# Mixture-of-experts rows added to the output by indirect DMA instead of gathered and added at the end

**Profile.** How to read it: one execution, slowest core, us unless ns; L and a number is a source line. 1 busy time by engine, 2 the same in 40 slices (tenths; PEclk the granted TensorE clock), 3 DMA queues, 4 the chain that set the end, 5 groups by cost and what they waited for, 6 DMA issues and landing times.

```text
span 300.6 us, 5404 instructions
## 1 busy us (share of the span) xinstructions
PE 238.7 (79%) x1341; PEld 178.0 (59%) x1342; DVE 155.8 (52%) x592; ACT 131.3 (44%) x228; POOL 107.0 (36%) x129
## 2 busy tenths in 40 slices
PE   6667887888879787887959995279999999999700
PEld 6245543544645462454549984178888889888600
DVE  5669164554546445764815694115445455455316
ACT  3470547496353344673433451124544545445200
POOL 6226023362205430732533465512323323333310
PEclk9756889799995988776687999859999999999965
DMA  7700380053000100101110112211111111111048
GB/s 204 291 0 1 80 272 1 0 172 118 4 8 28 35 11 9 44 9 38 44 46 21 44 52 75 88 35 38 45 46 47 37 44 38 40 44 35 19 145 274
DMA packets 19835, 19.41 MB, mean 65 GB/s; under 512 B 2866, under 2 KB 16503, under 8 KB 19814
## 3 DMA queue, kind: packets, MB, share of 16 engines
q1 hardware_dynamic: 16704, 14.66, 16.4%
q0 software_dynamic: 2272, 4.24, 4.3%
q10 hardware_dynamic: 838, 0.25, 0.4%
HBM read 12.60 MB, written 6.73 MB: 64 GB/s over the span
## 4 chain that ended last, share of the span: by engine, by line
PE 59%; DVE 16%; issue 8%; ACT 4%; another core or an unknown queue 4%; SPq 3%; DMA 3%; POOL 2%; POOLq 0%; ACTq 0%; DVEq 0%
PE work L591 12%; PE st L569 6%; PE opv L579 6%; PE st L570 6%; PE st L571 6%; PE opv L664 5%; PE work L638 3%; PE st L654 3%; PE work L541 2%; DVE nmx L950 2%; PE work L683 2%; PE work L695 2%; PE work L574 2%; SPq L365 1%
## 5 line engine op out<-in xcount | busy, mean ns | idle before, releaser
L501 POOL DMA_INDIRECT yr<-xb,ridx x39 | 38.4, 986 | 80.5 <-DVE xb L881 79.2
L732 ACT ACTIVATE qt<-st 128x512 f32<-128x512 f32 x39 | 23.3, 598 | 52.2 <-PE st L571 39.6
L591 PE MATMUL work<-wd_s,xnT 128*128 x312 | 43.2, 283 | 3.0 <-DVE xb L881 3.0
L481 POOL DMA_INDIRECT xg<-xs,row x32 | 32.7, 1021 | 34.6 <-DVE row L1029 25.5
L591 PEld LDWEIGHTS work<-wd_s,xnT 128*128 128x128 f32 x312 | 39.6, 199 | 3.7 <-issue 3.7
L569 PE MATMUL st<-split,qs_odd 128*128 x78 | 35.8, 459 | 5.5 <-DVE qs_odd L869 4.1
L809 ACT ACTIVATE ex<-st 77x1024 f32<-77x1024 f32 x32 | 32.5, 1020 | 15.8 <-PE st L654 15.7
L869 DVE TENSOR_TENSOR qs_odd<-work,qs_odd 128x128 fp32r<-128x128 f32 x39 | 11.3, 291 | 53.4 <-ACT qs_odd L736 51.6
L950 DVE TENSOR_REDUCE nmx<-work 128x4 f32<-128x308 f32 x64 | 26.5, 472 | 18.9 <-PE work L638 18.9
L570 PE MATMUL st<-split,qs_odd 128*128 x78 | 32.2, 413 | 0.0
L571 PE MATMUL st<-split,qs_odd 128*128 x78 | 32.0, 410 | 0.0
(11 more groups left out here) (166 smaller groups left out, 387.0 us busy)
## 6 DMA issues: line engine op xcount, KB each, us to landing
wgu_s<-wgu_dram SPq DMA_DIRECT2D x8, 512.0 KB, 5.6
xb<-xg SPq DMA_DIRECT2D x39, 65.0 KB
wd_s<-wd_dram SPq DMA_DIRECT2D x8, 256.0 KB, 4.2
xs<-yr SPq DMA_DIRECT2D x4, 512.0 KB, 5.1
xb<-x_dram SPq DMA_DIRECT2D x4, 256.0 KB, 5.8
yr<-xb,ridx POOLq DMA_INDIRECT x39
xg<-padrow SPq DMA_DIRECT2D x8, 65.0 KB
xg<-xs,row POOLq DMA_INDIRECT x32
```

The source lines that it names most:

```text
L481: pool.indirect_dma_start(out=xg, out_offset=bass.IndirectOffsetOnAxis(ap=row[:, t, k:k + 1], axis=0), in_=xs[:, t, k, :], in_offset=None) ...
L501: pool.indirect_dma_start(out=yr, out_offset=bass.IndirectOffsetOnAxis(ap=ridx[:, slot:slot + 1], axis=0), in_=ysb[:, slot, :], in_offset= ...
L591: last = nc.tensor.matmul(work[1][:, 0:D], hT[:, c % 2, P * n:P * n + P], wd_s[:, bass.ds(down_e, 1), D * n:D * n + D].rearrange("p a n -> ...
L732: nc.scalar.activation(sg[:, c % 2, :], st[:, c % 2, :], ACT.Silu).then_inc(s_silu, 1)
```

**Starting point.**

- median of 3 runs: 300.94 us (297.95 to 301.07)
- profiled execution: 302.42 us, span 300.6 us
- TensorE matmul: 238.7 us busy, 79% of the span
- VectorE: 155.8 us, 52%
- ScalarE: 131.3 us, 44%
- GpSimd: 107.0 us, 36%
- tile scatters (L501): 39, of 986 ns on GpSimd
- mean granted TensorE clock: 0.86

**Computes.**

```python
x = x + xattn(layernorm(x), ctx, Wq, bq, Wkv, bkv, Wo, bo)   # x: (4, 512, 128), 16 heads, 77 keys
x = x + moe(layernorm(x), gate_w, wg, wu, wd)                # 8 experts, inner width 512

def moe(x, gate_w, wg, wu, wd):
    logits = x_flat @ gate_w.T
    top_v, top_i = top_k(logits, 2)
    probs = softmax(top_v)
    combine = einsum("tk,tke->et", probs, one_hot(top_i, 8))
    for e in range(8):
        hidden = silu(x_flat @ wg[e].T) * (x_flat @ wu[e].T)
        acc = acc + combine[e][:, None] * (hidden @ wd[e].T)
    return acc
```

**Patch.** The expert's rows go straight to the output. The rows' indices now name tokens. x2 is stored to the output from the attention on, batch by batch; a phase's first scatter waits for the stores of its batches. Each scatter adds to the output in DRAM, and waits until the one before it has landed, since a token's two rows can lie in neighbouring tiles. `yr`, its loads, the additions and the final stores are gone.

```diff
--- before.py
+++ after.py
@@ -31,7 +31,7 @@
 TILES = B * L * TOPK // P + E - 1
 DUMMY = TILES - B * L * TOPK // P
 ROWW = D + 2
-RET = B * L * TOPK
+TOKENS = B * L
 LAST = TILES - 1
 BEFORE = 5
 STAGED = 4
@@ -49,7 +49,7 @@
 
 def xattn_moe(nc, x, ctxT, wq, bq, stack, wk, wv, wo, bo, gateT, wgu, wd, low, out):
     xg = nc.dram_tensor("xg", (E * SPAN + DUMMY * P, ROWW), F32, kind="Internal").ap()
-    yr = nc.dram_tensor("yr", (RET + P, D), F32, kind="Internal").ap()
+    out_rows = out.rearrange("b l d -> (b l) d")
 
     with ExitStack() as ctx:
         def sb(name, shape, dt=F32):
@@ -128,7 +128,6 @@
         xs = sb("xs", [P, NT, TOPK, ROWW])
         xn = xs[:, :, 0, 0:D].rearrange("p (b t) d -> p b t d", b=B)
 
-        yb = xs[:].rearrange("p t k w -> p (t k w)")[:, 0:NT * TOPK * D].rearrange("p (t k d) -> p t k d", k=TOPK, d=D)
         x2T = sb("x2T", [D, L])
         lg = sb("lg", [P, LT, E])
         top = sb("top", [P, LT, 8])
@@ -198,17 +197,15 @@
         s_xs = sem("s_xs"); s_x2t = sem("s_x2t"); s_x2T = sem("s_x2T")
         s_g = sem("s_g"); s_lg = sem("s_lg"); s_gap = sem("s_gap"); s_gexp = sem("s_gexp"); s_prob = sem("s_prob")
         s_chosen = sem("s_chosen"); s_rk = sem("s_rk"); s_pos = sem("s_pos"); s_row = sem("s_row")
-        s_disp = [sem(f"s_disp{b}") for b in range(B)]; s_out = sem("s_out")
+        s_disp = [sem(f"s_disp{b}") for b in range(B)]; s_out = [sem(f"s_out{b}") for b in range(B)]
         s_warm = sem("s_warm"); s_pad = sem("s_pad"); s_padw = sem("s_padw"); s_tab = sem("s_tab")
         s_ld = [sem(f"s_ld{n}") for n in range(2)]
         s_meta = sem("s_meta")
         s_t = sem("s_t"); s_eT = sem("s_eT"); s_elo = sem("s_elo"); s_whi = sem("s_whi"); s_wlo = sem("s_wlo"); s_wlo2 = sem("s_wlo2"); s_gate = sem("s_gate"); s_up = sem("s_up")
         s_silu = sem("s_silu"); s_hid = sem("s_hid"); s_h = sem("s_h"); s_hT = sem("s_hT")
         s_d = sem("s_d"); s_y = sem("s_y")
-        s_ret = [sem(f"s_ret{n}") for n in range(YR)]
+        s_added = sem("s_added")
         s_ks3 = sem("s_ks3"); s_end = sem("s_end"); s_second = sem("s_second");
-        s_yb = [sem(f"s_yb{n}") for n in range(B)]
-        s_fin = sem("s_fin")
 
 
 
@@ -332,7 +329,13 @@
                 load_x(b)
             for e in range(STAGED):
                 load_wgu(e)
+            def store_x2(b):
+                sp.wait_ge(s_x2, b + 1)
+                sp.dma_start(out[b].rearrange("(t p) d -> p t d", p=P), x2[b]).then_inc(s_out[b], 16)
+
             for b in range(B):
+                if b >= 2:
+                    store_x2(b - 2)
                 sp.wait_ge(s_nm, b + 1)
                 for n in range(2):
                     sp.dma_start(qs[b % 2][ROW_MAX + n:P:32, :, :].bitcast(F32),
@@ -370,11 +373,14 @@
                     sp.wait_ge(s_x2, 1)
                     for b in range(PHASE_BATCHES[0]):
                         sp.wait_ge(s_disp[b], 16 * LT * TOPK)
+                    store_x2(2)
                 elif t == PHASE_AT[1]:
                     sp.wait_ge(s_tab, 2)
                     sp.wait_ge(s_disp[2], 16 * LT * TOPK)
                 elif t == PHASE_AT[2] - 5:
                     pads()
+                elif t == PHASE_AT[1] + 1:
+                    store_x2(3)
                 elif t == PHASE_AT[2]:
                     sp.wait_ge(s_tab, 3)
                     sp.wait_ge(s_disp[3], 16 * LT * TOPK)
@@ -384,15 +390,9 @@
                 for c in range(2):
                     load(2 * i + c, FIRST + c)
             load(LAST, LAST)
-            for n in range(YR):
-                sp.wait_ge(s_ret[n], 16 * ((TILES + YR - 1 - n) // YR))
+            sp.wait_ge(s_added, 16 * TILES)
             for b in range(B):
-                sp.dma_start(yb[:, LT * b:LT * b + LT].rearrange("p t k d -> p t (k d)"),
-                             yr[TOPK * L * b:TOPK * L * (b + 1), :].rearrange("(t p k) d -> p t (k d)", p=P, k=TOPK)).then_inc(s_yb[b], 16)
-            for b in range(B):
-                sp.wait_ge(s_fin, 2 * b + 2)
-                sp.dma_start(out[b].rearrange("(t p) d -> p t d", p=P), x2[b]).then_inc(s_out, 16)
-            sp.wait_ge(s_out, 16 * B)
+                sp.wait_ge(s_out[b], 16)
 
         @block.gpsimd
         def _(pool):
@@ -433,13 +433,13 @@
                       allow_small_or_imprecise_dtypes=True).then_inc(s_cst, 1)
             pool.iota(head[:], [[SPAN, E]], base=0, channel_multiplier=0,
                       allow_small_or_imprecise_dtypes=True).then_inc(s_cst, 1)
-            pool.iota(ret_row[:], [[TOPK * P, NT], [1, TOPK]], base=0, channel_multiplier=TOPK,
+            pool.iota(ret_row[:], [[P, NT], [0, TOPK]], base=0, channel_multiplier=1,
                       allow_small_or_imprecise_dtypes=True).then_inc(s_cst, 1)
             rstd_1(1)
             pool.memset(padrow[:], 0.0).then_inc(s_pool, 1)
             done += 1
             pool.wait_ge(s_pool, done)
-            pool.iota(padrow[:, D + 1:D + 2], [[0, 1]], base=RET, channel_multiplier=1,
+            pool.iota(padrow[:, D + 1:D + 2], [[0, 1]], base=TOKENS, channel_multiplier=1,
                       allow_small_or_imprecise_dtypes=True).then_inc(s_pad, 1)
             pool.iota(base[:], [[SPAN, E]], base=0, channel_multiplier=0,
                       allow_small_or_imprecise_dtypes=True).then_inc(s_cst, 1)
@@ -491,16 +491,23 @@
                 pool.wait_ge(s_prob, b + 1)
                 pool.wait_ge(s_row, b + 1)
 
-            last_row = pool.to_reg(RET - 1)
+            last_row = pool.to_reg(TOKENS - 1)
 
             def step(t, c):
                 if c >= 2:
                     slot = (c - 2) % YR
+                    if c - 2 in PHASE_AT:
+                        phase = PHASE_AT.index(c - 2)
+                        for b in range(PHASE_BATCHES[phase - 1] if phase else 0, PHASE_BATCHES[phase]):
+                            pool.wait_ge(s_out[b], 16)
+                    at_least(pool, s_added, 16 * (t - 2))
+                    pool.nop(nofuse=True)
                     pool.wait_ge(s_y, t - 1)
                     pool.nop(nofuse=True)
-                    pool.indirect_dma_start(out=yr, out_offset=bass.IndirectOffsetOnAxis(ap=ridx[:, slot:slot + 1], axis=0),
+                    pool.indirect_dma_start(out=out_rows, out_offset=bass.IndirectOffsetOnAxis(ap=ridx[:, slot:slot + 1], axis=0),
                                             in_=ysb[:, slot, :], in_offset=None,
-                                            bounds_check=last_row, oob_is_err=False).then_inc(s_ret[slot], 16)
+                                            bounds_check=last_row, oob_is_err=False,
+                                            compute_op=ALU.add).then_inc(s_added, 16)
 
             for b in range(B - 1):
                 if b == 0:
@@ -875,7 +882,7 @@
                 if c >= 2:
                     dve.wait_ge(s_d, t - 1)
                     slot = (c - 2) % YR
-                    at_least(dve, s_ret[slot], 16 // YR * (t - 2 - slot))
+                    at_least(dve, s_added, 16 * (t - 1 - YR))
                     dve.wait_ge(s_meta, t - 1)
                     V.tensor_copy(ridx[:, slot:slot + 1], meta[:, bass.ds(t - 2, 1), 1])
                     V.tensor_scalar(ysb[:, slot, :], work[1][:, 0:D], meta[:, bass.ds(t - 2, 1), 0], None, ALU.mult).then_inc(s_y, 1)
@@ -1031,11 +1038,6 @@
                         V.tensor_copy(pad_at[:], head[0:1, :]).then_inc(s_end, 1)
 
             pipeline(dve, step)
-            for b in range(B):
-                dve.wait_ge(s_yb[b], 16)
-                for k in range(TOPK):
-                    V.tensor_tensor(x2[b], x2[b], yb[:, LT * b:LT * b + LT, k, :], ALU.add).then_inc(s_fin, 1)
-                    dve.wait_ge(s_fin, 2 * b + k + 1)
 
 
 # ---- launch: one core. The host only lays the inputs out: transposes, heads grouped in quads.
```

**Effect.** Run time went up by 10.9%.

The changed kernel takes 333.99 us (median of 10 runs, 330.88 to 338.76) against 300.98 us before: slower by 10.9%, ratio 1.1094 with a 95% interval of 1.104 to 1.1149. The profiled execution took 329.99 us with a span of 327.9 us, the shortest of its runs. Some executions of a kernel run one or two per cent longer than its others; every ratio here compares the fast ones alone, so it can differ a little from the ratio of two medians.

The account below looks back on a forecast made before the run. The prediction took a chain of waiting scatters, not TensorE, to bound the tile stage: 300.94 - 9.4 (end removed, plain chain added) + 15 (thirty additions of 0.5 us) = 306.5 us; it predicted 306 us, range 291 to 323 us.

Parts of the forecast that it names:

- the work behind the last scatter: At the end, a load of 3.76 us, eight additions and the last store were claimed to be all on the path.
- the stores of x2 in the attention: The four stores of x2 go out during the attention and were claimed to cost nothing.
- The 12 us: At the end: without the load, additions and last store the span would end near 288.6 us, 12 us less.
- a chain of scatters: In the tile stage, waiting scatters cycle every 2.87 us even as plain writes, over the tiles' 2.78 us; 29 cycles follow.
- GpSimd starts a scatter 0.75 us after what releases it: In the scatter chain, GpSimd was claimed to start a scatter 0.75 us after the releasing operation has ended.
- an adding scatter costs 0.5 us over a plain one of 2.12 us: In each scatter, reading the output's rows before writing was estimated at 0.5 us more; thirty times that is 15 us.
- the span ends soon after the last landing: At the end: with a plain chain's last scatter starting at 288.6 us, the span was claimed to end near 291.2 us.
- The forecast cycle: In the scatter chain: 2.12 us to the landing plus 0.75 us to the next start, plus 0.5 us for adding.
- The strongest way to the other side: In the scatter chain: the addition costs only 0.1 us and the start stays as quick as now, giving 294.5 us.

**Why the prediction was right in direction and missed in size.**

The main cause: the changed kernel adds each tile's rows to the output by a scatter that waits for the landing of the one before. Such a scatter takes 3.26 us on average to its landing, and the next starts 0.86 us later, so the cycle is 4.12 us where TensorE needs 2.78 us for a tile. Over 29 cycles that is 38.8 us. Only 6.9 us came back at the end. Neither half of the cause gives more than a small part of it alone: adding scatters without the wait, each to rows of its own, took 293.6 us (ratio to before 0.978, with an interval of 0.968 to 0.989); plain ones with the wait 304.3 us (1.0145, 1.004 to 1.025); both together 334.0 us (1.109, 1.104 to 1.115).

- That the work behind the last scatter lay on the path, and that the stores of x2 in the attention cost nothing: right as to the path. With these two edits alone, and plain scatters that do not wait, the kernel took 292.3 against 298.2 us. The 12 us forecast for it were not all there to win, though (last point), and a cost of the stores would show only beyond the spread of the runs, some 2 to 3 us.
- That a chain of scatters would replace TensorE as what sets the pace, from the tenth tile on, with TensorE slowed behind it through the four result buffers: right, and shown. In 70 us of the tile stage TensorE was busy for 70.0 us before and for 59.75 us after; VectorE waited 57.6 us for scatters to land.
- That GpSimd starts a scatter 0.75 us after what releases it: nearly right. It takes 0.81 to 0.90 us behind a landing, 0.86 on average, worth 3 us over 29 cycles.
- That an adding scatter costs 0.5 us over a plain one of 2.12 us, 2.62 us in all: this is the step that failed. It takes 3.26 us on average. The size of the addition was an estimate without a measurement behind it, and it is about twice that: full adding scatters land after 3.3 us in the median, full plain ones after 2.25 us. GpSimd is busy for 1.55 instead of 0.98 us, the first packet starts 2.12 instead of 1.55 us after the scatter's start, and 144 packets go out instead of 32, the last of which ends some 0.5 us later after the first. The base was low too: 2.12 us was read from the kernel's last scatter, whose rows are all padding. The forecast cycle was 3.37 us, the measured one 4.12: 0.75 us in 29 cycles, 22 us. With plain scatters one at a time, where the same sum gives a cycle of 2.87 us, it was 3.15 us: so 0.28 us of the 0.75 were missed without any addition (the restart's 0.11 us among them), 8 us, and 0.47 us by the addition, 14 us. With half of the rows in each adding scatter the cycle fell only to 3.81 us, and an adding scatter of padding alone still takes 2.69 us.
- That the span ends soon after the last landing: missed by 4.5 us. The trace of the kernel before had a drain on GpSimd of 7.08 us, from 285.8 us, hidden behind the loads and the additions; the prediction read the chain of waits, where only 0.22 us of it appear. With the tail gone it is last: SyncE was done at 323.1 us, the program ended at 327.9.

The sum with these sizes is 306.5 + 22 + 4.5 = 333 us, against 334.0 measured; the range, up to 323 us, allowed for about 0.55 us more on each addition and no drain. The strongest way to the other side named an addition of 0.1 us, which no run bears out.

The Trainium skill, in "DMA: Bandwidth & Descriptors", section "Rules for kernel authors", says that an accumulating DMA reads its destination and writes it later with nothing holding the bytes in between, and that one has to wait for the earlier DMA's semaphore. That is why the change could not add to shared rows without the wait; no run here adds to the same rows without it. The same page, section "Anatomy of one DMA — SWDGE (gpsimd) path", fits a DMA from GpSimd by 2.0 us plus its bytes over 436 thousand per us: as an estimate, 2.15 us for the 64 KB of a tile. The full plain scatter is near it (2.25 us); the adding one, at about 3.3 us, does not follow it.

**What to carry to other kernels.**

Before making independent transfers wait for each other, compare one whole cycle (engine time, landing and the restart of the issuing engine) with the pace of the stage, and take the price of the landing from a transfer with real data; a short cycle costs nothing while it stays under that pace and everything above it, times the number of tiles. Work at the end is worth only what ends behind it: look in the trace for what else runs beside it, here a queue's drain, before counting all of it as a gain. Adding in DRAM cost little here where every scatter had rows of its own (293.6 against 292.3 us for plain ones, with overlapping intervals), and much where each addition had to see the last one.

**What the runs showed of the hardware.**

- An adding scatter of 128 rows of 512 bytes keeps GpSimd busy for 1.55 us instead of 0.98, sends 144 packets instead of 32, and lands after about 3.3 us instead of 2.25. With 64 rows: 1.41 us, 80 packets, 2.9 us. With rows that are all dropped it still takes 2.69 us (128 rows) or 2.50 us (64), against 2.10 to 2.12 us for a plain one of 128.
- At the end of the program GpSimd's drain takes 7.07 to 7.08 us from just ahead of a last plain scatter and 7.5 to 7.7 us with an adding one, and ends about 4.6 us beyond the point where SyncE has seen the landing. It ended the program in all five kernels that had no other work behind the last scatter.
- DMA engines that are twice as busy with the additions' small packets (0.33 against 0.16 of their time from 210 to 280 us) did not slow TensorE, busy for all of the 70 us either way, and the packets of the loads beside them took 9.7% of the engines' time against 9.8%.
